# Picks of the relative values as transposes into the score ring, summed by VectorE, with the final sum on GpSimd

## Chip, cores and metric

One core of one Trainium2 chip. The metric is the device time of one execution in microseconds (us), the median of the runs shown.

## What is computed

A layer: layer norm, then attention with relative position tables beside a mixture of experts, both added to the input. The change lies in the attention, for 2 batches of 2048 tokens, 16 heads of 16 dimensions (32 pairs of batch and head, all called heads below):

```python
rel_k = relative_k[rel_pos]          # rel_pos = j - i + 255, taken as numpy takes an index
rel_v = relative_v[rel_pos]
scores = einsum('bhld,bhrd->bhlr', Q, K) * scale + einsum('bhld,lrd->bhlr', Q, rel_k)
attn = softmax(scores)
out = einsum('bhlr,bhrd->bhld', attn, V) + einsum('bhlr,lrd->bhld', attn, rel_v)
```

The last term, the **relative values**, is what the change touches: for each query the probabilities of its near keys times a row of `relative_v` that depends on the distance alone.

## The kernel before

Three phases follow each other: `project` (layer norm and the projections), `attend` (attention) and `mix` (output projection and experts). `attend` handles one **unit** per step: 128 queries of one head against 2048 keys, so 16 units a head and 512 units in all. It is a software pipeline written out by hand: at step k every engine runs its part of several units, each a fixed lag behind (`LAG_S` = 3 for the scores, `LAG_X` = 5 for the turned scores and the exponentials, `LAG_PV` = 6 for the values), and each engine goes through its instructions in the written order, held by semaphores.

Names for what follows. In a step TensorE (PE) does, in this order: the turned scores of one pair of key banks (transposes of `skewed`, L938, and products, L946), two score banks (L904), two banks of relative-key products (L887, the items `rel`), a part of the relative values (L999), the values (probabilities times V, L972), then turned scores and score banks of the other pair, the maximum (L918, L919), more values and more of the relative values. VectorE (DVE) searches each score bank for its maximum (L1136, L1140), ScalarE (ACT) exponentiates (L1067) and moves the `rel` banks out (L1059); DVE and ACT cast probabilities to fp16 (L1160, L1075), and GpSimd (POOL) subtracts to get the low halves (L851, `low_part`, three of four banks; DVE does the fourth, L1168).

Scores, relative-key products and the maximum share a **ring of four PSUM banks**. `bank_items(k)` lists the seven items of a step in the order in which they take banks, and `wait_bank` makes PE wait until the reader of the item four places earlier is done with its bank.

Eight units, a **half** of a head, share the relative values. `rel_values` builds, over eight steps, sums in which the 16 output dimensions stand in 128 PSUM partitions with eight shifts of the query; `mask_values` (L1193, DVE) writes them masked to `rel_out`. At step k = 8h + 21 (`LAG_SEL`), as the last thing of PE's step, `pick_values` (L1014) multiplies the eight 128x128 fp32 blocks of `rel_out` by a constant `pick` of 16 columns, which turns them and adds the eight shifts at once, into part of PSUM bank 6 (`s_ps`). At the start of the next step DVE's `output` adds `o_sum` (L1201) and multiplies by `inv_sum` (L1204), and `read_out` (L1179, L1180) fetches the next half's sums from the other part of bank 6 (`o_ps`). SP stores the result six steps later.

A pick falls on k mod 16 = 5 or 13; **even picks** (5) and **odd picks** (13) alternate. GpSimd also splits V for the next head (`v_part`, L836 to L840, two calls in each of the steps k mod 16 = 7 to 10, behind that step's low parts), so these steps come two to five after an even pick. The step of a pick is called K below, the next ones K+1, K+2 and so on.

Of the kernel before, what the change touches and what calls it, by code (L numbers as in the profile page):

```python
# [27 lines left out]
ALU = mybir.AluOpType  # L28
# [89 lines left out]
LAG_O = LAG_SEL + 1  # L118
# [73 lines left out]
def project(nc, hbm, keep):  # L192

    with ExitStack() as ctx:
# [165 lines left out]
        def _(pool):  # L360
            ident, pick, shift_mask = keep["ident"], keep["pick"], keep["shift_mask"]
# [8 lines left out]
            for j in range(SHIFTS):  # L370

                if j:
                    pool.wait_ge(s_id, j + 2)
                nc.gpsimd.affine_select(out=pick[:, :], in_=pick[:, :], compare_op=ALU.not_equal, fill=1.0,
                                        base=-DK * j, pattern=[[-1, DK]], channel_multiplier=1).then_inc(s_id, 1)
# [3 lines left out]
            pool.wait_ge(s_id, SHIFTS + 3)  # L379
# [173 lines left out]
def attend(nc, hbm, keep):  # L553

    with ExitStack() as ctx:
# [27 lines left out]
        rel_out = sb("rel_out", [P, HALF_C, SHIFT_GROUPS, SHIFTS])  # L583
        part_max = sb("part_max", [P, 2, 8])
# [6 lines left out]
        o_ps, s_ps = psum[6][:, 0:HALF_C * VW], psum[6][:, HALF_C * VW:HALF_C * (VW + DK)]  # L591
# [29 lines left out]
        s_sel = sem("b_rel_values_picked")  # L621
# [38 lines left out]
        def wait_bank(it, kind, k, n):  # L660
# [4 lines left out]
            if i >= 0:  # L665
# [79 lines left out]
        def _(sp):  # L745
# [8 lines left out]
            def step(it, k):  # L754
# [42 lines left out]
                if i == HALF_C - 1 and h >= 0 and exists(it, h * HALF_C):  # L797
# [15 lines left out]
        def _(pool):  # L813
# [64 lines left out]
        def _(pe):  # L878
# [74 lines left out]
            def values(it, u, e):  # L953
# [52 lines left out]
            def pick_values(it, h, i):  # L1006

                if i == 0:

                    pe.wait_ge(s_rle, it * (2 * HALF_STEP) + 2 * h + 2)
                    if h:
                        pe.wait_ge(s_o, it * HALF_STEP + h)
# [3 lines left out]
                if i == HALF_C - 1:  # L1017
                    ins.then_inc(s_sel, 1)

            def step(it, k):  # L1020
# [96 lines left out]
        def _(dve):  # L1117
# [65 lines left out]
            def mask_values(it, h, part):  # L1183
# [3 lines left out]
                if part == 0 and h:  # L1187
                    dve.wait_ge(s_sel, it * HALF_STEP + h)
# [702 lines left out]
```

## Time and profile before

| | |
|---|---|
| median of 3 runs | 3481.03 us (3480.51 to 3482.59) |
| profiled execution | 3486.41 us, its span 3485.2 us |
| TensorE, granted clock in the span | 0.951 of full speed |
| busy: PE, DVE, ACT, POOL | 93%, 79%, 76%, 63% of the span |
| attention | from about 180 to 2917 us |
| from an odd pick to the next even one, and on to the next odd one | 41.53 and 43.14 us, 32 of each |

The steps repeat to within hundredths of a microsecond from head to head, so one odd and one even pick, with the steps behind them, stand for all. Rows of the trace give the start in us from the span's start, then the duration. A matmul's duration includes its way through the array: back-to-back matmuls overlap, and their pitch is read from the starts.

### The profile page before, as it was taken

Reading aid. Unit: us, or ns where it says so; the run is one execution under the profiler, and the core shown is the slowest. Engines: PE = TensorE matmul, PEld = TensorE weight load, DVE = VectorE, ACT = ScalarE, POOL = GpSimd, SP = SyncE. Lnnn points to the kernel's source line nnn. Section 1 sums busy time; section 2 is a strip of 40 time slices with the busy share of each in tenths; the row PEclk is TensorE's granted clock in tenths of the full one; section 3 lists DMA queues with packets and bytes.
Section 4 is the critical chain, followed back from the end, with each engine's and each line's share of the span. In section 5 each row is a group of like instructions: output and inputs, shape, how many; then the busy total and the mean of one; then the engine's idle time right before and its main releaser. Section 6 shows DMA issues by size and latency. Waiting matters only on the chain. (4 is left out here: it accounts for less than half of the span.)

```text
span 3485.2 us, 166713 instructions
## 1 busy us (share of the span) xinstructions
PE 3231.7 (93%) x65430; PEld 2576.3 (74%) x65430; DVE 2768.4 (79%) x7853; ACT 2633.0 (76%) x5852; POOL 2205.2 (63%) x2407
## 2 busy tenths in 40 slices
PE   7589999999999999999999999999999996999990
PEld 4357777777777777777777777777777785579980
DVE  6478888888888888888888888888888885534443
ACT  3288888888888888888888888888888883244440
POOL 0167777777777777777777777777777764700006
PEclk9779999999999999999999999999999997589995
DMA  6666666666666666666666666666666664712224
GB/s 211 227 228 213 220 218 221 218 221 221 215 222 220 222 221 223 221 221 223 219 219 221 222 222 219 224 219 222 218 218 223 219 212 161 236 53 66 64 61 143
DMA packets 356377, 701.33 MB, mean 201 GB/s; under 512 B 59545, under 2 KB 168706, under 8 KB 355346
## 3 DMA queue, kind: packets, MB, share of 16 engines
q1 hardware_dynamic: 349458, 673.92, 59.7%
q0 software_dynamic: 6144, 16.79, 1.5%
q8 instruction: 522, 8.55, 1.1%
q14 instruction: 253, 2.07, 0.2%
HBM read 343.02 MB, written 347.46 MB: 198 GB/s over the span
## 5 line engine op out<-in xcount | busy, mean ns | idle before, releaser
L851 POOL TENSOR_TENSOR pt_near<-pt_full,pt_near 128x512 f16<-128x512 f32 (+3 forms) x1984 | 1844.7, 959 | 662.9 <-DVE pt_near L1160 662.8
L1067 ACT ACTIVATE pt_full<-pb,exp_bias 128x512 f32<-128x512 f32 x2048 | 1315.1, 689 | 324.5 <-PE pb L946 240.4
L999 PEld LDWEIGHTS pb<-pt_near,table_high 128*128 128x128 f16 x18432 | 794.7, 97 | 153.4 <-issue 117.2
L999 PE MATMUL pb<-pt_near,table_high 128*128 128x64 f16 (+6 forms) x18432 | 884.7, 187 | 17.0 <-DVE rel_out L1193 16.5
L1140 DVE TENSOR_REDUCE part_max<-pb 128x1 f32<-128x512 f32 (+3 forms) x1376 | 770.5, 574 | 114.7 <-PE pb L904 114.0
L999 PE MATMUL pb<-pt_near,table_low 128*128 128x64 f16 (+6 forms) x9216 | 851.5, 187 | 0.0
L999 PEld LDWEIGHTS pb<-pt_near,table_low 128*128 128x128 f16 x9216 | 772.7, 96 | 0.1
L1136 DVE CUSTOM_DVE_ANT_0 near_sum<-pb,skewed 128x512 bf16<-128x512 f32 (+3 forms) x1216 | 675.5, 571 | 114.6 <-PE pb L904 86.2
L938 PE MATMUL pb<-ident,skewed 128*128 128x128 f32 x3840 | 625.0, 286 | 6.9 <-ACT q_max L1091 4.8
L1160 DVE CAST pt_near<-pt_full 128x512 f16<-128x512 f32 (+3 forms) x1280 | 542.4, 474 | 0.3 <-PE pb L972 0.3
L972 PE MATMUL pb<-v_head,pt_near 128*128 128x33 f16 x13440 | 501.0, 178 | 2.3 <-POOL pt_near L851 2.2
L1059 ACT COPY rel<-pb 128x384 f32<-128x384 f32 x1024 | 438.6, 487 | 36.8 <-PE pb L887 33.7
L972 PEld LDWEIGHTS pb<-v_head,pt_near 128*128 128x128 f16 x13440 | 431.3, 96 | 30.4 <-POOL pt_near L851 15.6
L938 PEld LDWEIGHTS pb<-ident,skewed 128*128 128x128 f32 x3840 | 412.0, 143 | 31.8 <-ACT q_max L1091 10.9
L1075 ACT CAST pt_near<-pt_full 128x512 f16<-128x512 f32 (+3 forms) x896 | 427.6, 528 | 0.0
L904 PE MATMUL pb<-k_stack,q_stack 48*128 48x512 f16 (+3 forms) x2592 | 404.5, 336 | 23.1 <-DVE part_max L1136 18.0
L946 PE MATMUL pb<-q_max,k_stack 50*128 50x128 f16 x8192 | 410.0, 220 | 14.1 <-ACT pt_full L1067 13.6
L946 PEld LDWEIGHTS pb<-q_max,k_stack 50*128 50x128 f16 x8192 | 232.3, 94 | 181.6 <-issue 153.1
L1471 POOL DMA_INDIRECT stage<-y_slots_scratch,slot x64 | 60.8, 950 | 365.7 <-DMA y_slots_scratch<-y_group 346.5
L1168 DVE TENSOR_TENSOR pt_far<-pt_full,pt_far 128x512 f16<-128x512 f32 (+3 forms) x416 | 278.8, 670 | 0.0
L1075 ACT CAST pt_far<-pt_full 128x512 f16<-128x512 f32 (+3 forms) x416 | 248.0, 596 | 0.0
L887 PE MATMUL pb<-rk_stack,q_stack 48*128 48x384 f16 x1024 | 170.2, 327 | 43.9 <-DMA q_stack<-planes_scratch 30.8
(183 smaller groups left out, 4087.6 us busy)
## 6 DMA issues: line engine op xcount, KB each, us to landing
skewed<-rel_scratch SPq DMA_DIRECT2D x256, 576.0 KB, 5.5
rel_scratch<-rel SPq DMA_DIRECT2D x416, 319.5 KB, 3.4
rel_scratch<-rel SPq DMA_DIRECT2D x320, 320.0 KB, 2.8
skewed<-rel_scratch SPq DMA_DIRECT2D x64, 512.0 KB, 4.5
skewed<-rel_scratch SPq DMA_DIRECT2D x64, 448.0 KB, 4.4
k_stack<-planes_scratch SPq DMA_DIRECT2D x192, 96.0 KB, 4.8
planes_scratch<-planes SPq DMA_DIRECT2D x64, 256.0 KB, 2.3
rel_scratch<-rel SPq DMA_DIRECT2D x64, 256.0 KB, 2.7
```

The lines of the kernel that those rows point to most:

```text
L851: ins = nc.gpsimd.tensor_tensor(pt_piece(c, 1, a, z, near), pt_full[e][:, (a - 4 * g) * P:(z - 4 * g) * P], pt_piece(c, 0, a, z, near), AL ...
L904: ins = nc.tensor.matmul(ps[:, a - bank * CH:z - bank * CH], q_stack[b][tile_rows(tile), c * P:(c + 1) * P], k_stack[b][tile_rows(tile), k ...
L938: nc.tensor.matmul(x_ps[e % 2][:, (blk - 4 * g) * P:(blk - 4 * g + 1) * P], skewed[u % 4][:, col:col + P], keep["ident"][:, :], is_transpo ...
L946: ins = nc.tensor.matmul(x_ps[e % 2][:, i * P:(i + 1) * P], k_stack[b][tile_rows(tile, STACK + 2), kind_of(c, blk), col:col + P], q_max[u ...
L972: ins = nc.tensor.matmul(o_ps[:, i * VW:(i + 1) * VW], src[:, cols], rhs, start=(blk == 0 and part == 0), stop=(blk == NB - 1 and part == 1))
L999: ins = nc.tensor.matmul(acc[:, c0:c1, :], keep[table][:, w:w + P], pt_near[half][:, part, c0:c1, d - M_LO, a * SHIFTS:(a + 1) * SHIFTS], ...
L1059: nc.scalar.copy(rel[k % 2][:, n * half:(n + 1) * half], bank_of("rel", k, n)[:, 0:half]).then_inc(s_ge, 1)
L1067: nc.scalar.activation(pt_full[e][:, :], x_ps[e % 2][:, :], ACT.Exp, bias=exp_bias[:, 0:1]).then_inc(s_exp, 1)
L1075: ins = nc.scalar.copy(pt_piece(c, 0, a, z, near), pt_full[e][:, (a - 4 * g) * P:(z - 4 * g) * P])
L1136: ins = nc.vector.tensor_tensor_reduce(out=near_sum[:, col:col + z - a], in0=src, in1=skewed[k % 4][:, col:col + z - a], scale=1.0, scalar ...
L1140: ins = nc.vector.tensor_reduce(best, src, axis=AX.X, op=ALU.max)
L1160: ins = nc.vector.tensor_copy(pt_piece(c, 0, a, z, near), pt_full[e][:, (a - 4 * g) * P:(z - 4 * g) * P])
```

## The change

`pick_values` no longer multiplies by `pick`: it transposes the eight blocks of `rel_out` against the identity, four into each of two banks of the ring, which enters the items `("pick", ..., 0)` and `("pick", ..., 1)` behind the seven of the step K. DVE's new `sum_values`, at the start of step K+1, adds the eight shifts with two `tensor_reduce` of 128x512 to 128x64 each into `rel_sum` (SBUF). The final addition and multiplication move to GpSimd's new `output`, one step later (K+2), between that step's low parts and its `v_part`. The store by SP is issued two steps after that (K+4, before: K+8). PE's `values` no longer waits for `s_o`. The constant `pick` and its nine GpSimd instructions at the program's start go.

```diff
-LAG_O = LAG_SEL + 1
+LAG_O = LAG_SEL + 2
+PICK_BANKS = 2
+PICK_C = HALF_C // PICK_BANKS
...
-            ("scores", k - LAG_S, 1), ("scores", k - LAG_S, 3), ("max", k - LAG_A, 0)]
+            ("scores", k - LAG_S, 1), ("scores", k - LAG_S, 3), ("max", k - LAG_A, 0)] + \
+        [("pick", k - LAG_SEL, n) for n in range(PICK_BANKS) if (k - LAG_SEL) % HALF_C == 0]
...
+                elif last == "pick":
+                    nc.tensor.wait_ge(s_rp, PICK_BANKS * (u // HALF_C) + m + 1)
...
-                if i == HALF_C - 1 and h >= 0 and exists(it, h * HALF_C):
+                if i == 2 and h >= 0 and exists(it, h * HALF_C):
...
+            def output(it, h):
+                pool.wait_ge(s_rp, PICK_BANKS * (h + 1))
+                pool.wait_ge(s_or, it * HALF_STEP + h + 1)
...
+                nc.gpsimd.tensor_tensor(out[h % 2][:, :, :], rel_sum[h % 2][:, :, :], o_sum[h % 2][:, :, :],
+                                        ALU.add).then_inc(s_o1, 1)
+                pool.wait_ge(s_o1, it * HALF_STEP + h + 1)
+                nc.gpsimd.tensor_tensor(out[h % 2][:, :, :], out[h % 2][:, :, :],
+                                        inv_sum[h % 2][:, :, :].to_broadcast([P, HALF_C, DK]), ALU.mult).then_inc(s_o, 1)
...
-                    if u >= 2 * HALF_C:
-                        pe.wait_ge(s_o, it * HALF_STEP + u // HALF_C - 1)
...
-                ins = nc.tensor.matmul(s_ps[:, i * DK:(i + 1) * DK],
-                                       rel_out[:, i, :, :].rearrange("p a b -> p (a b)"), keep["pick"][:, :],
-                                       start=True, stop=True)
...
+                wait_bank(it, "pick", h * HALF_C, n)
+                for i in range(PICK_C):
+                    ins = nc.tensor.transpose(bank_of("pick", h * HALF_C, n)[:, i * P:(i + 1) * P],
+                                              rel_out[:, PICK_C * n + i, :, :].rearrange("p a b -> p (a b)"), keep["ident"][:, :])
+                ins.then_inc(s_sel, 1)
...
-            def output(it, h):
+            def sum_values(it, h, n):
...
+                src = bank_of("pick", h * HALF_C, n)[:, :].rearrange("p (c s d) -> p c d s", c=PICK_C, s=SHIFTS)
+                nc.vector.tensor_reduce(rel_sum[h % 2][:, PICK_C * n:PICK_C * (n + 1), :], src,
+                                        axis=AX.X, op=ALU.add).then_inc(s_rp, 1)
```

On PE, around an odd pick (the 20th of the program), the order before; names in brackets are the semaphores waited for (`b_rel_on_chip`: ACT has moved a `rel` bank out; `b_scores_searched`: DVE has searched a score bank; `b_q_max`: ACT has read the maximum):

```order
L1014 MATMUL pb<-pick_dim,rel_out 128x16 [waits b_out,b_rel_values_on_chip]
L1014 MATMUL pb<-pick_dim,rel_out 128x16 x7
L938 MATMUL pb<-ident,skewed 128x128 [waits b_exp,b_q_max]
L938 MATMUL pb<-ident,skewed 128x128 [waits b_exp]
L938 MATMUL pb<-ident,skewed 128x128 x3
L946 MATMUL pb<-q_max,k_stack 128x128 x8
L904 MATMUL pb<-k_stack,q_stack 128x512 [waits b_rel_on_chip]
L904 MATMUL pb<-k_stack,q_stack 128x512 [waits b_scores_searched]
L887 MATMUL pb<-rk_stack,q_stack 128x384 [waits b_scores_searched]
L887 MATMUL pb<-rk_stack,q_stack 128x384 [waits b_q_max]
```

and the same place now (line numbers of the changed kernel: L1026 the picks, L952 for L938, L960 for L946, L918 for L904, L901 for L887):

```order
L1026 MATMUL pb<-ident,rel_out 128x128 [waits b_rel_on_chip,b_rel_values_on_chip]
L1026 MATMUL pb<-ident,rel_out 128x128 x3
L1026 MATMUL pb<-ident,rel_out 128x128 [waits b_scores_searched]
L1026 MATMUL pb<-ident,rel_out 128x128 x3
L952 MATMUL pb<-ident,skewed 128x128 [waits b_exp,b_q_max]
L952 MATMUL pb<-ident,skewed 128x128 [waits b_exp]
L952 MATMUL pb<-ident,skewed 128x128 x3
L960 MATMUL pb<-q_max,k_stack 128x128 x8
L918 MATMUL pb<-k_stack,q_stack 128x512 [waits b_scores_searched]
L918 MATMUL pb<-k_stack,q_stack 128x512 [waits b_q_max]
L901 MATMUL pb<-rk_stack,q_stack 128x384 [waits b_rel_values_summed] x2
```

The two relative-key products of step K+1 now take the banks of the two pick items, and wait each for one of DVE's sums. On DVE, at the same pick, before:

```order
L1150 TENSOR_REDUCE neg_max<-part_max 128x1 [waits b_max_turned,b_scores_searched]
L1152 TENSOR_REDUCE max_parts<-part_max 128x2
L1201 TENSOR_TENSOR pb<-pb,o_sum 128x128 [waits b_out_stored1,b_out_read,b_rel_values_picked]
L1204 TENSOR_TENSOR out<-pb,inv_sum 128x128 [waits b_out_steps]
L1179 RECIPROCAL inv_sum<-pb 128x8 [waits b_out,b_pt_used]
L1180 TENSOR_REDUCE o_sum<-pb 128x128
L1140 TENSOR_REDUCE part_max<-pb 128x1 [waits b_scores0,b_skewed3]
```

and now:

```order
L1160 TENSOR_REDUCE neg_max<-part_max 128x1 [waits b_max_turned,b_scores_searched]
L1162 TENSOR_REDUCE max_parts<-part_max 128x2
L1211 TENSOR_REDUCE rel_sum<-pb 128x64 [waits b_out,b_rel_values_turned] x2
L1189 RECIPROCAL inv_sum<-pb 128x8 [waits b_out,b_pt_used]
L1190 TENSOR_REDUCE o_sum<-pb 128x128
L1150 TENSOR_REDUCE part_max<-pb 128x1 [waits b_scores0,b_skewed3]
```

Two sums stand where the two 128x128 operations stood; each waits for its own bank of transposes. On GpSimd, two steps after an even pick (the low parts of step K+2, then the first two `v_part` of the next head), before:

```order
L851 TENSOR_TENSOR pt_near<-pt_full,pt_near 128x512 [waits b_high_vector] x2
L851 TENSOR_TENSOR pt_near<-pt_full,pt_near 128x128 [waits b_high_scalar]
L851 TENSOR_TENSOR pt_near<-pt_full,pt_near 128x384
L838 CAST v_head<-v_in 128x16x16 [waits b_v_in0,b_pt_used]
L840 TENSOR_TENSOR v_head<-v_in,v_head 128x16x16 [waits b_v_parts]
L851 TENSOR_TENSOR pt_near<-pt_full,pt_near 128x512 [waits b_high_vector] x2
```

and now:

```order
L850 TENSOR_TENSOR pt_near<-pt_full,pt_near 128x128 [waits b_high_scalar]
L850 TENSOR_TENSOR pt_near<-pt_full,pt_near 128x384
L861 TENSOR_TENSOR out<-rel_sum,o_sum 128x128 [waits b_out_stored0,b_out_read,b_rel_values_summed]
L864 TENSOR_TENSOR out<-out,inv_sum 128x128 [waits b_out_steps]
L837 CAST v_head<-v_in 128x16x16 [waits b_v_in0,b_pt_used]
L839 TENSOR_TENSOR v_head<-v_in,v_head 128x16x16 [waits b_v_parts]
L850 TENSOR_TENSOR pt_near<-pt_full,pt_near 128x512 [waits b_high_vector] x2
```

The two operations of `output` stand ahead of the splitting of V and of the low parts of step K+3.

## Rows read from the trace of the kernel before

**Rows 1.** Busy time by engine in two stretches: odd to even pick, even to odd.

```profile
core 0: us, PE busy (x) PEld busy (x) DVE busy (x) ACT busy (x) POOL busy (x), PEclk, DMA share, GB/s
1504.94:1546.47 41.53, 41.12 (x975) 33.17 (x970) 35.95 (x114) 37.40 (x88) 28.72 (x32) 1.00 0.59 188
1546.47:1589.61 43.14, 41.60 (x968) 33.43 (x965) 39.60 (x110) 37.26 (x84) 35.10 (x40) 1.00 0.76 251
```

**Rows 2.** PE in order of time, from an odd pick: start, duration, line, operation.

```profile
1504.94 1.94 PE L1014 MATMUL pb<-pick_dim,rel_out 128*128 128x16 f32 x16
1506.73 0.74 PE L938 MATMUL pb<-ident,skewed 128*128 128x128 f32 x5
1507.40 0.40 PE L946 MATMUL pb<-q_max,k_stack 50*128 50x128 f16 x8
...
1507.85 0.32 PE L887 MATMUL pb<-rk_stack,q_stack 48*128 48x384 f16 x2
```

**Rows 3.** The same view: eight fp32 transposes in a row, in `project`.

```profile
29.20 1.07 PE L514 MATMUL pa<-ident,xn 128*128 128x128 f32 x8
```

**Rows 4.** One line's instructions, duration in ns min/median/max: single fp32 transposes.

```profile
L514 PE MATMUL pa<-ident,xn x64: 272/273/445, 11.0 to 124.0; 128*128 128x128 f32 x64
```

**Rows 5.** DVE in order of time around the odd pick; in brackets idle before and releaser.

```profile
1505.90 0.16 DVE L1152 TENSOR_REDUCE max_parts<-part_max 128x2 bf16<-128x10 f32 x1
1506.91 0.30 DVE L1201 TENSOR_TENSOR pb<-pb,o_sum 128x128 f32<-128x128 f32 x1 [0.85 <-PE pb L1014]
1507.25 0.29 DVE L1204 TENSOR_TENSOR out<-pb,inv_sum 128x128 f32<-128x128 f32 x1
1507.46 0.20 DVE L1179 RECIPROCAL inv_sum<-pb 128x8 f32<-128x8 f32 x1
1507.57 0.37 DVE L1180 TENSOR_REDUCE o_sum<-pb 128x128 f32<-128x256 f32 x1
1508.15 0.69 DVE L1140 TENSOR_REDUCE part_max<-pb 128x1 f32<-128x512 f32 x1 [0.21 <-PE pb L904]
1508.76 0.68 DVE L1136 CUSTOM_DVE_ANT_0 near_sum<-pb,skewed 128x512 bf16<-128x512 f32 x1
```

**Rows 6.** The view of Rows 2 from an even pick: PE.

```profile
1546.47 1.94 PE L1014 MATMUL pb<-pick_dim,rel_out 128*128 128x16 f32 x16
...
1549.28 0.32 PE L887 MATMUL pb<-rk_stack,q_stack 48*128 48x384 f16 x2
```

**Rows 7.** The view of Rows 5 around the even pick: DVE.

```profile
1546.75 0.16 DVE L1152 TENSOR_REDUCE max_parts<-part_max 128x2 bf16<-128x10 f32 x1
1548.44 0.30 DVE L1201 TENSOR_TENSOR pb<-pb,o_sum 128x128 f32<-128x128 f32 x1 [1.53 <-PE pb L1014]
...
1549.61 0.69 DVE L1136 CUSTOM_DVE_ANT_0 near_sum<-pb,skewed 128x512 bf16<-128x512 f32 x1
```

**Rows 8.** GpSimd in order of time, low parts of step K+2 of the odd pick.

```profile
1515.44 3.45 POOL L851 TENSOR_TENSOR pt_near<-pt_full,pt_near 128x512 f16<-128x512 f32 x3 [1.25 <-DVE pt_near L1160]
```

**Rows 9.** GpSimd in order of time, from step K+2 of the even pick to K+6.

```profile
1556.59 3.59 POOL L851 TENSOR_TENSOR pt_near<-pt_full,pt_near 128x512 f16<-128x512 f32 x4 [1.15 <-DVE pt_near L1160]
1560.13 0.87 POOL L838 CAST v_head<-v_in 128x256 f16<-128x256 f32 x1
...
1579.48 2.42 POOL L851 TENSOR_TENSOR pt_near<-pt_full,pt_near 128x128 f16<-128x128 f32 x3 [0.36 <-DVE pt_near L1160]
```

**Rows 10.** Groups by shape, GpSimd, 300 to 2880 us: count | busy us, mean ns.

```profile
L851 POOL TENSOR_TENSOR pt_near<-pt_full,pt_near 128x128 f16<-128x128 f32 x305 | 134.7, 442 | 53.0 <-DVE pt_near L1160 53.0
```

**Rows 11.** The view of Rows 4 for a GpSimd addition with a broadcast operand.

```profile
L836 POOL TENSOR_TENSOR v_full<-v_in,rv_lo x32: 723/1181/1190, 176.7 to 2752.1; 128x256 f32<-128x256 f32 x32
```

**Rows 12.** ACT in order of time, step K+6 of the even pick.

```profile
1575.33 0.69 ACT L1067 ACTIVATE pt_full<-pb,exp_bias 128x512 f32<-128x512 f32 x1 [0.43 <-POOL pt_near L851]
```

**Rows 13.** PE in order of time, steps K+6 and K+7 of the even pick.

```profile
1576.39 0.40 PE L946 MATMUL pb<-q_max,k_stack 50*128 50x128 f16 x8
...
1580.00 0.39 PE L904 MATMUL pb<-k_stack,q_stack 48*128 48x512 f16 x3 [0.57 <-DVE part_max L1136]
```

More of the change, by code:

```diff
@@ L360, in _ @@
         def _(pool):
-            ident, pick, shift_mask = keep["ident"], keep["pick"], keep["shift_mask"]
+            ident, shift_mask = keep["ident"], keep["shift_mask"]
             nc.gpsimd.memset(keep["blank"][:, :], 0.0).then_inc(s_id, 1)
@@ L364, in _ @@
             nc.gpsimd.memset(ident[:, :], 0.0).then_inc(s_pre, 1)
-            nc.gpsimd.memset(pick[:, :], 0.0).then_inc(s_pre, 1)
             nc.gpsimd.memset(shift_mask[:, :], 1.0).then_inc(s_pre, 1)
-            pool.wait_ge(s_pre, 3)
+            pool.wait_ge(s_pre, 2)
             nc.gpsimd.affine_select(out=ident[:, :], in_=ident[:, :], compare_op=ALU.not_equal,
                                     fill=1.0, base=0, pattern=[[-1, P]], channel_multiplier=1).then_inc(s_id, 1)
[L370 to L375, printed above, removed]
             nc.gpsimd.affine_select(out=shift_mask[:, :], in_=shift_mask[:, :], compare_op=ALU.is_ge, fill=0.0,
                                     base=-DK * (SHIFTS - 1), pattern=[[DK, SHIFTS]], channel_multiplier=1).then_inc(s_id, 1)
-            pool.wait_ge(s_id, SHIFTS + 3)
+            pool.wait_ge(s_id, 3)
             nc.gpsimd.affine_select(out=shift_mask[:, :], in_=shift_mask[:, :], compare_op=ALU.is_ge, fill=0.0,
@@ L499, in _ @@
         def _(pe):
-            pe.wait_ge(s_id, SHIFTS + 4)
+            pe.wait_ge(s_id, 4)
             pe.wait_ge(s_w, 16 * weights)
@@ L583, in attend @@
         rel_out = sb("rel_out", [P, HALF_C, SHIFT_GROUPS, SHIFTS])
+        rel_sum = [sb(f"rel_sum{i}", [P, HALF_C, DK]) for i in range(2)]
         part_max = sb("part_max", [P, 2, 8])
@@ L860, in step @@
                         low_part(it, u, e)
+                h, j = half_at(k, LAG_O)
+                if j == 0 and h >= 0 and exists(it, h * HALF_C):
+                    output(it, h)
                 if V0 <= k % NB < V0 + len(V_STAGES) // 2 and exists(it, (k // NB + 1) * NB):
@@ L1044, in step @@
                 if h >= 0 and j == 0 and exists(it, h * HALF_C):
-                    for i in range(HALF_C):
-                        pick_values(it, h, i)
+                    for n in range(PICK_BANKS):
+                        pick_values(it, h, n)
             pipeline(pe, step)
@@ L1193, in mask_values @@
                 nc.vector.tensor_tensor(dst, src, mask.to_broadcast([P, half_a, HALF_C, SHIFTS]), ALU.mult).then_inc(s_rle, 1)
-            def output(it, h):
-                dve.wait_ge(s_sel, it * HALF_STEP + h + 1)
-                dve.wait_ge(s_or, it * HALF_STEP + h + 1)
+            def sum_values(it, h, n):
+                dve.wait_ge(s_sel, PICK_BANKS * h + n + 1)
                 if h >= 2:
-                    dve.wait_ge(s_ow[h % 2], it * (16 * HALF_STEP // 2) + 16 * (h // 2))
-                nc.vector.tensor_tensor(s_ps.rearrange("p (c n) -> p c n", c=HALF_C), s_ps.rearrange("p (c n) -> p c n", c=HALF_C),
-                                        o_sum[h % 2][:, :, :], ALU.add).then_inc(s_o1, 1)
-                dve.wait_ge(s_o1, it * HALF_STEP + h + 1)
-                nc.vector.tensor_tensor(out[h % 2][:, :, :], s_ps.rearrange("p (c n) -> p c n", c=HALF_C),
-                                        inv_sum[h % 2][:, :, :].to_broadcast([P, HALF_C, DK]), ALU.mult).then_inc(s_o, 1)
+                    dve.wait_ge(s_o, it * HALF_STEP + h - 1)
+                src = bank_of("pick", h * HALF_C, n)[:, :].rearrange("p (c s d) -> p c d s", c=PICK_C, s=SHIFTS)
+                nc.vector.tensor_reduce(rel_sum[h % 2][:, PICK_C * n:PICK_C * (n + 1), :], src,
+                                        axis=AX.X, op=ALU.add).then_inc(s_rp, 1)
             nc.vector.memset(q_stack[0][:, :], 0.0).then_inc(s_pre, 1)
@@ L1218, in step @@
                 adding, turning = exists(it, a), exists(it, t)
-                h, j = half_at(k, LAG_O)
+                h, j = half_at(k, LAG_SEL + 1)
                 if j == 0 and h >= 0 and exists(it, h * HALF_C):
-                    output(it, h)
+                    for n in range(PICK_BANKS):
+                        sum_values(it, h, n)
                 h, j = half_at(k, LAG_PV + HALF_C)
@@ L1840, in program @@
             keep["table_low"] = sbi("table_low", [P, TABLE_N * DK], FP16)
-            keep["pick"] = sbi("pick_dim", [P, DK])
             keep["blank"] = sbi("blank", [CLEAR, D])
```

17 lines of the change are left out of this document (8 added, 9 removed).

## Prediction

> **What bounds the kernel now.** I read first the busy time by stretch. Between two odd picks the program needs 41.53 + 43.14 = 84.67 us, and 32 such pairs fill the attention. In the stretch behind the odd pick PE is busy for 41.12 of 41.53 us at full granted clock: it is the bound, and what it saves is time saved. Behind the even pick it is busy for 41.60 of 43.14 us while DVE has 39.60 and GpSimd 35.10: PE is ahead of others there now and then [rows 1]. Then I read the order of time around one pick of each sort, engine by engine. The picks hold PE for 1506.73 - 1504.94 = 1.79 us, and as long at the even pick [rows 2, 6]. DVE has nothing to do meanwhile: it waits 0.85 us at the odd pick and 1.53 us at the even one [rows 5, 7]. All times below count from the first pick's start (1504.94 odd, 1546.47 even); a shift is the new time minus the old one, and a negative shift is a gain.
>
> **PE's saving.** Sixteen fp32 passes go (eight multiplications, each recorded as two matmuls), eight transposes come. Eight fp32 transposes in a row took 1.07 us, one takes 0.273, so the pitch is (1.07 - 0.27) / 7 = 0.114 us and the eight hold PE for 0.91 us [rows 3, 4]. The five transposes behind the pick give about the same (0.67 us up to the next line, the change of line included) [rows 2]. PE saves 1.79 - 0.91 = 0.88 us a pick.
>
> **What DVE's sums take back, odd pick.** DVE is free at 1506.06, that is at 1.12 [rows 5]. A sum reads 512 fp32 elements a partition from PSUM; the search that reads as many takes 0.69 us and the next instruction starts 0.61 behind it [rows 5]. The view of `sum_values` steps by 16 elements inside; `read_out`'s reduction steps by 16 too and takes 0.37 for 256 elements, so I add nothing for that [rows 5]. The sums thus run from 1.15 to 1.84 and from 1.76 to 2.45. The first transposes of step K+1, its turned scores and scores need neither, but its two relative-key products do: they have the banks of the two picks. They started at 1507.85, that is 2.91, together (0.32 us for both) [rows 2]; 0.88 earlier is 2.03. The first finds its bank free, the second waits until about 2.50. PE stands for 0.47 us, and everything behind it there waits too: relative values, values, the other scores. **Odd pick: -0.88 + 0.47 = -0.41 us.** DVE's `read_out`, which ended at 1507.94 (3.00), now ends at about 2.93, before the values need it, and its next search starts at 2.95 where it started at 3.21. So DVE is ahead as well, by 0.26, and behind an odd pick it has 41.53 - 35.95 = 5.6 us to spare to stay so [rows 1].
>
> **Even pick.** Here DVE is free at 0.44 and the first sum waits for four transposes: 4 x 0.114 = 0.46, plus the 0.19 between PE's last pick (the next line starts at 1.78) and DVE's start at 1.97 [rows 6, 7]. The sums run from 0.65 to 1.34 and from 1.26 to 1.95; the second product was due at 2.81 - 0.88 = 1.93 and starts at about 2.00 [rows 6]. PE is ahead by 0.81 after it. DVE's first search started at 3.14 and can start at 2.5: ahead by 0.64 [rows 7].
>
> **GpSimd's part of that.** The added pair of operations is 128x128. One side of the price: twice the 0.44 us of the 128x128 subtraction and a hand-over between them of some 0.07, so 0.95 us [rows 10]. Other side: the fp32 addition of one shape took either 0.72 or 1.18 us, so something holds it for 0.46 us, and two held operations cost 0.95 + 0.92 = 1.9 us [rows 11]. A gain is excluded, nothing leaves GpSimd here. I take 1.2, nearer to the free price, since a held operation needs the wrong neighbour on DVE and there are only two. Behind the odd pick this is free: GpSimd has idled 1.25 us each step [rows 8]. Behind the even pick it isn't. From 1556.59 on GpSimd works without a pause, low parts and the splitting of V in turn, up to a gap of 0.36 us at 1579.48 [rows 9]. That chain starts 0.64 earlier, with DVE, gets 1.2 us longer, and its low parts in steps K+3 to K+6 so come 0.56 later than before. ACT already waits for them: the exponential at 1575.33 had waited 0.43 us and ended at 1576.02, 0.37 ahead of the turned scores that need it at 1576.39 [rows 12, 13]. A delay of 0.56 leaves PE 0.19 to 0.25 late at that point, all of its 0.81 gone. In the next step PE had waited 0.57 us for DVE [rows 13]; DVE, which was held up less, is still some 0.2 to 0.3 ahead, so PE waits less there and leaves with that. **Even pick: -0.25 us**, with -0.81 (all hidden) and +0.1 as the ends.
>
> A word on what may hold GpSimd: the Trainium skill, page "SBUF — State Buffer", section "Who interferes with whom", says that VectorE and GpSimd share one pair of ports under an exclusive lock, and that a VectorE instruction with two inputs from SBUF, or a cast in a two-port mode, shuts out a GpSimd instruction that reads SBUF for its whole length, while a `tensor_reduce` never does. The two levels of rows 11 agree with a lock. By that rule the new sums lengthen nothing on GpSimd, but the two new GpSimd operations, which stand beside DVE's subtraction and casts, would both be held, the dear end of 1.9 us.
>
> **Edits that cost nothing.** The picks wait for ring banks (ACT's last copy of `rel`, DVE's search of bank 1), both read in the same step before the picks begin; the next scores wait for DVE's last search, done at 0.86 or earlier, where PE needs it at 1.8. PE's wait for `s_o` goes, but the wait for `read_out` that stands before it was the later one. SP's store moves four steps forward, where GpSimd has been done for over a step, so nothing of SP's queue stands behind it for long. The nine GpSimd instructions at the start end long before PE's first transpose, which waits for other things. Once, at the end of the attention, the chain pick, sums, two GpSimd operations is about 0.3 us longer than pick and two DVE operations.
>
> **The sum.** 32 x (0.41 + 0.25) = 21.1 us less, 0.3 us more at the end: 20.8 us. The profiled execution took 3486.41 us, 5.4 above the median of the runs; from it 3465.6, from the median 3481.03 - 20.8 = **3460 us**. I give it for the median.
>
> **Rivals.** (a) GpSimd's extra work finds room, say the held operations come out short: then the even pick keeps its 0.81, and 32 x 1.22 = 39 us go: 3442. For it: PE, DVE and ACT all move forward together; against it: the unbroken chain of rows 9. (b) Both GpSimd operations are held: 1.9 us put the low parts 1.26 late, PE 0.9 late at 1576.39, and 0.57 of wait gives back only part: the even pick loses about 0.3, the odd one's 0.41 hardly outweighs it: 32 x 0.11 = 3.5 us, 3477. This is also what the rule of the page above makes of it. (c) Slower: the sums. They stand ahead of PE's relative-key products, so each 0.1 us more a sum is 0.2 us of PE. With a length S the second sum ends at 1.1 + 2S (odd) and 0.6 + 2S (even) against 2.03 and 1.93; the two waits eat PE's 1.76 us a pair when S is about 0.95. With twice 0.69, if the stepping view costs double, PE loses 0.97 and 0.55 us a pair: 32 x 1.5 = 49 us, 3530. Against it stands `read_out`'s 0.37 us with the same step. (d) The change does not do what it says to the time: in both stretches another engine's chain turns out to set the pace and the saving becomes idle time of PE, within a few us of 3481. Against it: 0.41 us of idle PE in 41.53.
>
> **How the numbers follow.** Forecast as reckoned 0.58, (a) 0.18, (b) 0.12, (c) 0.06, (d) 0.06. A measurement of this kernel can tell about 0.2%, 7 us, from no change. Faster: forecast and (a), and half of (b): 0.83. Same: the other half of (b) and part of (d): 0.10. Slower: (c) and a little of (d): 0.07. Range: from odd -0.5 with even -0.81 (42 us less, 3439) to odd -0.3 with even +0.1 (6.4 us less, 3474); it leaves out (c), (d) and most of (b).
>
> **What would show it.** PE's picks at about 0.9 us; in step K+1 PE waiting before a relative-key product for DVE's sum, near 0.5 us at odd picks and under 0.1 at even ones; the sums at 0.69 us each; the two GpSimd operations at about 0.45 to 0.6 each; behind even picks longer waits of ACT for GpSimd in steps K+4 to K+6 and 42.9 us from an even pick to the odd one, 41.1 from an odd pick to the even one. The prediction fails if the sums last over 0.9 us, if PE waits for the products at even picks too, or if GpSimd's chain hides its addition.

## Result and profile after

The changed kernel takes 3467.91 us (median of 6 runs, 3463.60 to 3472.96) against 3480.53 us of the kernel before (6 runs): a ratio of 0.9963, 95% interval 0.9950 to 0.9976, or 12.6 us less. 20.8 us were forecast, to 3460, in a range of 3439 to 3474. Repeated later beside other kernels it took 3464.40 us, 0.9950 (0.9936 to 0.9963). The profiled execution is one of the quicker ones, 3465.44 us, with a span of 3463.7.

Line numbers move: L1026 are the picks, L952 stands for L938, L960 for L946, L918 for L904, L901 for L887, L1011 for L999, L984 for L972, L850 for L851, L1077 for L1067, L1101 for L1091, L1211 are the sums, L861 and L864 GpSimd's final sum. The busy time of the changed kernel by stretch, odd pick to even pick and on to the next odd one, to be held against [rows 1]:

```profile
core 0: us, PE busy (x) PEld busy (x) DVE busy (x) ACT busy (x) POOL busy (x), PEclk, DMA share, GB/s
1580.88:1621.96 41.08, 40.60 (x965) 32.36 (x962) 36.67 (x114) 37.36 (x88) 29.54 (x34) 1.00 0.60 190
1537.72:1580.88 43.16, 41.24 (x961) 32.71 (x957) 40.58 (x110) 37.40 (x84) 35.95 (x42) 1.00 0.77 251
```

The stretch behind an odd pick fell from 41.53 to 41.08 us; in eight of 31 it is about 40.73. The one behind an even pick stayed: 43.14 before, 43.16 or 43.42 now. From the first pick to the last the profile took 2640.99 us before and takes 2624.36 now, 16.6 us less or 0.53 a pair on the mean. PE at the odd pick (start, duration, line, operation), against [rows 2]:

```profile
1580.88 1.07 PE L1026 MATMUL pb<-ident,rel_out 128*128 128x128 f32 x8
1581.79 0.71 PE L952 MATMUL pb<-ident,skewed 128*128 128x128 f32 x5
...
1582.88 0.70 PE L901 MATMUL pb<-rk_stack,q_stack 48*128 48x384 f16 x2
```

The picks hold PE for 1581.79 - 1580.88 = 0.91 us instead of 1.79. But the two relative-key products, which took 0.32 us together, now take 0.70: the second stands for a sum. DVE at the same pick:

```profile
1581.84 0.16 DVE L1162 TENSOR_REDUCE max_parts<-part_max 128x2 bf16<-128x10 f32 x1
1581.91 1.28 DVE L1211 TENSOR_REDUCE rel_sum<-pb 128x64 f32<-128x512 f32 x2
...
1583.51 0.68 DVE L1150 TENSOR_REDUCE part_max<-pb 128x1 f32<-128x512 f32 x1
```

The sums run from 1.03 to 2.31 after the pick's start, and PE's weight loads wait for them (waits from 300 to 2880 us: us in total, times, longest):

```profile
PEld pb L901 <- DVE rel_sum L1211: 16.3, 49, 0.5
```

Of the 49 waits, 19 are at odd picks, nearly all of 0.48 us at the weight load; there PE's next work starts 2.63 us after the pick, where it starts at 2.28 when there is no wait, so PE loses 0.35. The other 30 are at even picks, each of 0.24 us at the weight load, of which PE loses about 0.1.

Behind the even pick, GpSimd's chain of [rows 9], from step K+2 on:

```profile
1546.93 3.59 POOL L850 TENSOR_TENSOR pt_near<-pt_full,pt_near 128x512 f16<-128x512 f32 x4 [1.11 <-DVE pt_near L1170]
1550.49 0.90 POOL L861 TENSOR_TENSOR out<-rel_sum,o_sum 128x128 f32<-128x128 f32 x1
1551.47 0.47 POOL L864 TENSOR_TENSOR out<-out,inv_sum 128x128 f32<-128x128 f32 x1
1551.88 0.61 POOL L837 CAST v_head<-v_in 128x256 f16<-128x256 f32 x1
...
1570.74 2.42 POOL L850 TENSOR_TENSOR pt_near<-pt_full,pt_near 128x128 f16<-128x128 f32 x3 [0.36 <-DVE pt_near L1170]
```

The chain starts 9.21 us after the pick (1546.93 - 1537.72) where it started at 10.12: 0.91 earlier, about what PE saved. Its pause of 0.36 us ends 33.02 us after the pick (1570.74 - 1537.72); before, 1579.48 - 1546.47 = 33.01. The final sum has used up the lead to the hundredth. PE's lead goes with it (steps K+5 and K+6, then ACT there):

```profile
1558.80 0.66 PE L952 MATMUL pb<-ident,skewed 128*128 128x128 f32 x4 [0.17 <-ACT q_max L1101]
...
1564.16 0.77 PE L952 MATMUL pb<-ident,skewed 128*128 128x128 f32 x5 [0.17 <-ACT q_max L1101]
...
1571.27 0.39 PE L918 MATMUL pb<-k_stack,q_stack 48*128 48x512 f16 x3 [0.57 <-DVE part_max L1146]
```

```profile
1560.98 0.69 ACT L1077 ACTIVATE pt_full<-pb,exp_bias 128x512 f32<-128x512 f32 x1 [0.43 <-POOL pt_near L850]
1562.69 1.26 ACT L1077 ACTIVATE pt_full<-pb,exp_bias 128x512 f32<-128x512 f32 x2
1563.84 0.27 ACT L1101 CAST q_max<-pb 128x128 f16<-128x128 f32 x1
```

ACT's exponential waits for a low part, the copy of `q_max` stands further back in ACT's queue, and PE's next step waits for that copy. Before, PE hardly waited for it (the same waits, kernel before and changed kernel):

```profile
PE pb L938 <- ACT q_max L1091: 0.5, 3, 0.2
PE pb L952 <- ACT q_max L1101: 14.3, 84, 0.5
```

The wait of 0.57 us for DVE in step K+7 is as long as before [rows 13]. DVE's subtraction at the end of step K+6 shows why (GpSimd's low parts of that step, then DVE; first the kernel before, then the changed one):

```profile
1572.78 3.58 POOL L851 TENSOR_TENSOR pt_near<-pt_full,pt_near 128x512 f16<-128x512 f32 x3
1575.85 1.05 DVE L1168 TENSOR_TENSOR pt_far<-pt_full,pt_far 128x512 f16<-128x512 f32 x1
...
1564.23 3.40 POOL L850 TENSOR_TENSOR pt_near<-pt_full,pt_near 128x512 f16<-128x512 f32 x3
1566.98 1.20 DVE L1178 TENSOR_TENSOR pt_far<-pt_full,pt_far 128x512 f16<-128x512 f32 x1
```

Counted from the pick, DVE's subtraction starts 0.12 us earlier than before (29.26 against 29.38), but lasts 0.15 longer. In both it ends 0.54 to 0.55 us behind the last of these low parts, and so it does in each of 30 heads of either trace. DVE's lead ends there, and what DVE does in step K+7 keeps time with GpSimd's chain.

### The profile page after: what moved, and what is told of

Same layout as the page of the kernel before. It is cut to its first block and busy times, and to the rows that moved or that the text cites. A ratio compares the mean times of both kernels' runs of the same rounds, so it can differ in the third digit from the quotient of the medians.

```text
span 3463.7 us, 165894 instructions
## 1 busy us (share of the span) xinstructions
PE 3194.2 (92%) x64918; PEld 2524.8 (73%) x64918; DVE 2813.3 (81%) x7853; ACT 2634.6 (76%) x5852; POOL 2262.5 (65%) x2526
## 5 line engine op out<-in xcount | busy, mean ns | idle before, releaser
L850 POOL TENSOR_TENSOR pt_near<-pt_full,pt_near 128x512 f16<-128x512 f32 (+3 forms) x1984 | 1857.7, 965 | 583.8 <-DVE pt_near L1170 583.8
L1077 ACT ACTIVATE pt_full<-pb,exp_bias 128x512 f32<-128x512 f32 x2048 | 1313.5, 688 | 305.7 <-PE pb L960 183.9
L1011 PEld LDWEIGHTS pb<-pt_near,table_high 128*128 128x128 f16 x18432 | 794.6, 97 | 145.1 <-issue 106.4
L1011 PE MATMUL pb<-pt_near,table_high 128*128 128x64 f16 (+6 forms) x18432 | 884.8, 187 | 15.7 <-DVE rel_out L1203 14.6
L1011 PE MATMUL pb<-pt_near,table_low 128*128 128x64 f16 (+6 forms) x9216 | 851.4, 187 | 0.0
L1011 PEld LDWEIGHTS pb<-pt_near,table_low 128*128 128x128 f16 x9216 | 772.7, 97 | 0.0
L1146 DVE CUSTOM_DVE_ANT_0 near_sum<-pb,skewed 128x512 bf16<-128x512 f32 (+3 forms) x1216 | 675.6, 571 | 109.4 <-PE pb L918 85.0
L952 PE MATMUL pb<-ident,skewed 128*128 128x128 f32 x3840 | 621.6, 285 | 20.5 <-ACT q_max L1101 19.2
L1170 DVE CAST pt_near<-pt_full 128x512 f16<-128x512 f32 (+3 forms) x1280 | 532.3, 466 | 0.3 <-PE pb L984 0.3
L984 PE MATMUL pb<-v_head,pt_near 128*128 128x33 f16 x13440 | 507.2, 178 | 9.1 <-POOL pt_near L850 5.5
L984 PEld LDWEIGHTS pb<-v_head,pt_near 128*128 128x128 f16 x13440 | 431.6, 96 | 48.3 <-POOL pt_near L850 31.0
L952 PEld LDWEIGHTS pb<-ident,skewed 128*128 128x128 f32 x3840 | 409.0, 141 | 49.0 <-ACT q_max L1101 32.2
L918 PE MATMUL pb<-k_stack,q_stack 48*128 48x512 f16 (+3 forms) x2592 | 402.0, 336 | 24.3 <-DVE part_max L1146 18.0
L960 PE MATMUL pb<-q_max,k_stack 50*128 50x128 f16 x8192 | 409.8, 220 | 15.6 <-ACT pt_full L1077 13.6
L960 PEld LDWEIGHTS pb<-q_max,k_stack 50*128 50x128 f16 x8192 | 232.5, 95 | 183.9 <-issue 137.9
L1178 DVE TENSOR_TENSOR pt_far<-pt_full,pt_far 128x512 f16<-128x512 f32 (+3 forms) x416 | 293.8, 706 | 0.0
L901 PE MATMUL pb<-rk_stack,q_stack 48*128 48x384 f16 x1024 | 179.9, 326 | 39.2 <-DMA q_stack<-planes_scratch 30.5
```

The source lines that it names most:

```text
L850: ins = nc.gpsimd.tensor_tensor(pt_piece(c, 1, a, z, near), pt_full[e][:, (a - 4 * g) * P:(z - 4 * g) * P], pt_piece(c, 0, a, z, near), AL ...
L918: ins = nc.tensor.matmul(ps[:, a - bank * CH:z - bank * CH], q_stack[b][tile_rows(tile), c * P:(c + 1) * P], k_stack[b][tile_rows(tile), k ...
L952: nc.tensor.matmul(x_ps[e % 2][:, (blk - 4 * g) * P:(blk - 4 * g + 1) * P], skewed[u % 4][:, col:col + P], keep["ident"][:, :], is_transpo ...
L960: ins = nc.tensor.matmul(x_ps[e % 2][:, i * P:(i + 1) * P], k_stack[b][tile_rows(tile, STACK + 2), kind_of(c, blk), col:col + P], q_max[u ...
L984: ins = nc.tensor.matmul(o_ps[:, i * VW:(i + 1) * VW], src[:, cols], rhs, start=(blk == 0 and part == 0), stop=(blk == NB - 1 and part == 1))
L1011: ins = nc.tensor.matmul(acc[:, c0:c1, :], keep[table][:, w:w + P], pt_near[half][:, part, c0:c1, d - M_LO, a * SHIFTS:(a + 1) * SHIFTS], ...
```

## Experiments

All on the changed kernel. Theory A: the odd pick loses what PE waits for the second sum, and the even pick loses to GpSimd's final sum, which delays the low parts. The rivals put the even pick's loss on DVE's longer work (B), or say that GpSimd's operations cost wherever they stand (C). Below, "even" and "odd" are the most frequent lengths of the two stretches in the profile; ratios are against the kernel before.

**GpSimd's final sum on two elements.** The multiplication is changed in the same way, and the rest of `out` stays zero.

```diff
-nc.gpsimd.tensor_tensor(out[h % 2][:, :, :], rel_sum[h % 2][:, :, :], o_sum[h % 2][:, :, :],
+nc.gpsimd.tensor_tensor(out[h % 2][:, 0:1, 0:2], rel_sum[h % 2][:, 0:1, 0:2], o_sum[h % 2][:, 0:1, 0:2],
```

> GpSimd's two final operations are cut to one column block of two elements each (the rest of the attention output is left at zero); every wait and the order stay. Theory A (GpSimd's added 1.4 us of work behind the even pick, 0.90 + 0.47 in the trace, delays its low parts and eats PE's saving there): the stretch from an even pick to the odd one falls from 43.2 to 43.4 us to 42.4 to 42.7, the other one stays at 41.1, the time falls by 18 to 28 us against the changed kernel, to 3440 to 3450. Theory B (VectorE, which got 0.79 us more work a pick and is nearly full behind the even pick, eats it): the stretch stays at 43.2 and the time within 5 us of 3468.

3447.05 us, 0.9904 (0.9889 to 0.9919); even 42.73, odd 41.00. The time fell by 17 to 21 us against the changed kernel, the even stretch by 0.43, at the lower edge of what A has. The small operations still take much of GpSimd's time:

```profile
1540.84 0.64 POOL L862 TENSOR_TENSOR out<-rel_sum,o_sum 128x2 f32<-128x2 f32 x1
1541.56 0.26 POOL L865 TENSOR_TENSOR out<-out,inv_sum 128x2 f32<-128x2 f32 x1
1541.76 0.61 POOL L838 CAST v_head<-v_in 128x256 f16<-128x256 f32 x1
```

The splitting of V begins 0.92 us behind the start of the addition, in the changed kernel 1.39 (1551.88 - 1550.49). So 0.47 us were taken away, and 0.43 of it came out of the stretch. DVE's work was untouched, so B as the whole cause falls.

**The final sum in step K+7.**

```diff
-LAG_O = LAG_SEL + 2
+LAG_O = LAG_SEL + 7
```

> The whole final sum stays on GpSimd, but in step K+7 instead of K+2, behind the splitting of V, where GpSimd waits for VectorE. Theory A: as with the small operations, 42.4 to 42.7 us behind the even pick and 3440 to 3450 us. Theory B: no change, 3463 to 3473. Theory C (GpSimd's additions cost wherever they stand, because they hold VectorE's casts back): half of the gain at most, 3455 to 3463.

3453.81 us, 0.9920 (0.9907 to 0.9934); even 42.31, odd 41.49. The even stretch gave back 0.85 us, a little more than A expected. The odd stretch paid 0.41 for it, so the sum came out between A and C. GpSimd's chain in this kernel (even pick at 1530.93, odd pick at 1573.24):

```profile
1540.14 3.59 POOL L850 TENSOR_TENSOR pt_near<-pt_full,pt_near 128x512 f16<-128x512 f32 x4 [1.11 <-DVE pt_near L1170]
...
1563.01 2.41 POOL L850 TENSOR_TENSOR pt_near<-pt_full,pt_near 128x128 f16<-128x128 f32 x3 [0.36 <-DVE pt_near L1170]
...
1570.54 0.45 POOL L861 TENSOR_TENSOR out<-rel_sum,o_sum 128x128 f32<-128x128 f32 x1
1571.07 0.73 POOL L864 TENSOR_TENSOR out<-out,inv_sum 128x128 f32<-128x128 f32 x1
1572.30 1.30 POOL L850 TENSOR_TENSOR pt_near<-pt_full,pt_near 128x256 f16<-128x256 f32 x2 [0.50 <-DVE pt_near L1170]
```

The chain starts at 9.21 again, and its pause ends at 32.08 instead of 33.02: the lead is kept, and PE's waits for `q_max` are down to 0.4 us from 14.3. But K+7 of an even pick is the step ahead of an odd pick; there the final sum now runs into that pick's own low parts and casts, and DVE comes to the sums later (1.28 after the pick's start instead of 1.03), so PE waits longer for them.

**The products behind the relative values, in step K+1.**

```diff
+behind = first and j == 1
-if pair == 0 and exists(it, k):
+if pair == 0 and exists(it, k) and not behind:
     rel_products(it, k)
 if pair == 0 and first:
     for quarter in range(first):
         rel_values(it, h, j, quarter)
+if pair == 0 and exists(it, k) and behind:
+    rel_products(it, k)
```

> In step K+1 alone PE does the two relative-key products behind the first two quarters of the relative values (27 matmuls, 0.9 us) instead of ahead of them, so VectorE's second sum is done before its bank is asked for. Theory A (the 0.47 us that PE waits at an odd pick is lost for good): the stretch from the odd to the even pick falls from 41.1 to 40.6 to 40.7 us, the other one stays, the time falls by 11 to 16 us, to 3452 to 3457. Rival (the wait only moves to the next thing that VectorE or ScalarE delivers, or the later copy of the products delays ScalarE): within 4 us of 3468.

3468.24 us, 0.9964 (0.9950 to 0.9977): no gain. Even 43.24 or 43.5, odd 40.90. The wait is gone, but the odd stretch gains 0.18, not the 0.35 that PE had lost, and against the odd stretches that had no wait (40.73) it loses 0.17. On the mean over the profile it is as long as in the changed kernel (41.03 and 41.04). The rival has it; where the rest of the 0.35 went is not shown.

**Both.**

> Both edits together: final sum in step K+7 and the products behind the relative values in step K+1. Theory A: the gains add up, 40.6 and 42.4 to 42.7 us a stretch, 3425 to 3437 us. If the two losses share one limit (VectorE), no more than the better of the two alone.

3445.14 us, 0.9897 (0.9882 to 0.9912); even 42.40, odd 41.13. Here the order of the products is worth 0.36 us in the odd stretch, since the late final sum had made the wait longer, and 0.27 a pair, as the even one grew by 0.09. Better than either alone, 8 us short of what A expected.

**Final sums nine steps behind an even pick and three behind an odd one.** The order of the products as above.

```diff
+FINAL_LAGS = (LAG_SEL + 9, LAG_SEL + 3)
-h, j = half_at(k, LAG_O)
-if j == 0 and h >= 0 and exists(it, h * HALF_C):
-    output(it, h)
+for parity, lag in enumerate(FINAL_LAGS):
+    h, j = half_at(k, lag)
+    if j == 0 and h >= 0 and h % 2 == parity and exists(it, h * HALF_C):
+        output(it, h)
```

`o_sum` and `inv_sum` get four buffers instead of two (`h % 4`), and SP's store follows the same two lags.

> Products behind the relative values in step K+1, as before in this study, and GpSimd's final sum of an even pick nine steps after it, that of an odd pick three steps after it, both in steps in which GpSimd waits for VectorE; o_sum and inv_sum have four buffers for it. Theory A (a final sum costs only where GpSimd has no idle time, or where it runs into the step of a pick, as it did with both in step K+7, where the odd stretch rose to 41.5 us): even stretch 42.3, odd 40.6 to 40.9 us, 3430 to 3440 us. Rival (GpSimd's additions hold VectorE's casts wherever they stand): odd stretch 41.1 or more, 3445 or more.

3432.74 us, 0.9856 (0.9841 to 0.9871): the fastest kernel of this study, 48 us under the kernel before. By stretch, odd then even, and GpSimd behind the odd pick:

```profile
1482.01:1522.82 40.81, 40.39 (x965) 32.41 (x962) 37.29 (x114) 37.43 (x88) 30.73 (x36) 1.00 0.62 193
1522.82:1565.12 42.30, 40.79 (x960) 32.62 (x957) 40.20 (x110) 37.32 (x84) 35.09 (x40) 1.00 0.78 254
```

```profile
1490.63 0.45 POOL L863 TENSOR_TENSOR out<-rel_sum,o_sum 128x128 f32<-128x128 f32 x1
1491.16 0.73 POOL L866 TENSOR_TENSOR out<-out,inv_sum 128x128 f32<-128x128 f32 x1
1492.32 3.46 POOL L852 TENSOR_TENSOR pt_near<-pt_full,pt_near 128x512 f16<-128x512 f32 x3 [0.43 <-DVE pt_near L1176]
...
1500.44 0.46 POOL L863 TENSOR_TENSOR out<-rel_sum,o_sum 128x128 f32<-128x128 f32 x1
1500.97 0.46 POOL L866 TENSOR_TENSOR out<-out,inv_sum 128x128 f32<-128x128 f32 x1
1502.20 3.59 POOL L852 TENSOR_TENSOR pt_near<-pt_full,pt_near 128x512 f16<-128x512 f32 x4 [0.77 <-DVE pt_near L1176]
```

GpSimd still waits behind both final sums (0.43 and 0.77 us), so they do not make the low parts late here. The rival falls, since the time and the odd stretch lie where A has them: what costs is the place. Against the kernel before the even stretch gains 0.84 us and the odd one 0.71.

**The final sum back on VectorE, in step K+2.**

```diff
-    nc.gpsimd.tensor_tensor(out[h % 2][:, :, :], rel_sum[h % 2][:, :, :], o_sum[h % 2][:, :, :],
...
+    nc.vector.tensor_tensor(out[h % 2][:, :, :], rel_sum[h % 2][:, :, :], o_sum[h % 2][:, :, :],
```

> The GpSimd part alone undone: the final addition and multiplication go back to VectorE, at the start of step K+2, from rel_sum. Theory A (the even stretch is set by VectorE and GpSimd together, which hold each other up, and the final sum costs there on either engine): even stretch 42.6 to 43.2 us, odd 41.1; 3450 to 3468 us. Rival B (VectorE's load is the limit there): even stretch above 43.4, 3472 or more. Rival C (only GpSimd's is): as with the small GpSimd operations, 42.7 or less and 3447 or less.

3488.46 us, 1.0021 (1.0012 to 1.0030): slower than the kernel before. Even 43.6, odd 41.57; B's numbers. The load counts for more than B thought, as the durations in ns (min/median/max) show:

```profile
L1205 DVE TENSOR_TENSOR out<-rel_sum,o_sum x64: 281/833/898, 281.0 to 2929.7; 128x128 f32<-128x128 f32 x64
L1208 DVE TENSOR_TENSOR out<-out,inv_sum x64: 291/1135/1141, 281.9 to 2930.1; 128x128 f32<-128x128 f32 x64
```

In the kernel before, the same two operations, with one input in PSUM, took 0.30 and 0.29 us [rows 5]. Here, with both inputs in SBUF, they take 0.83 and 1.14. It is GpSimd that holds them: 124 of the 128 start while a low part runs on GpSimd and end 0.15 us behind its end. The last four have no GpSimd operation beside them:

```profile
2916.29 0.28 DVE L1205 TENSOR_TENSOR out<-rel_sum,o_sum 128x128 f32<-128x128 f32 x1
2916.61 0.29 DVE L1208 TENSOR_TENSOR out<-out,inv_sum 128x128 f32<-128x128 f32 x1
```

So this run doesn't tell DVE's own share of the even stretch from what GpSimd holds up in it.

**Every transpose twice.**

```diff
-for i in range(PICK_C):
+for i in list(range(PICK_C)) * 2:
```

> Every transpose of a pick is done twice, 16 instead of 8, so TensorE's saving of 0.9 us a pick is given back and the rest of the change stays. Theory A (behind the even pick GpSimd and VectorE set the pace, so TensorE's time is free there; behind the odd pick the second sum, then due at 2.5 to 2.6 us, still ends ahead of its product or close to it, so 0.4 to 0.5 of the 0.9 us show): even stretch 43.2 to 43.4, odd 41.5 to 41.6 us; 3476 to 3484 us. Rival (TensorE bounds both stretches): both 0.9 us longer, 3520 or more.

3512.91 us, 1.0091 (1.0077 to 1.0105); even 44.03, odd 41.58. Odd as expected (+0.50). Even not: it is 0.87 longer, nearly all of the 0.9 us. PE's time at the even pick isn't free. DVE there (even pick at 1559.77):

```profile
1560.87 0.69 DVE L1211 TENSOR_REDUCE rel_sum<-pb 128x64 f32<-128x512 f32 x1 [0.66 <-PE pb L1026]
1561.75 0.69 DVE L1211 TENSOR_REDUCE rel_sum<-pb 128x64 f32<-128x512 f32 x1 [0.18 <-PE pb L1026]
...
1562.87 0.69 DVE L1146 CUSTOM_DVE_ANT_0 near_sum<-pb,skewed 128x512 bf16<-128x512 f32 x1
```

DVE waits for the transposes at both banks, and its first search starts 3.10 us after the pick instead of 2.28. GpSimd's chain starts at 10.07 instead of 9.21, and its pause ends at 33.88 instead of 33.02. The pick stands at the head of the chain over DVE and GpSimd that sets the even stretch, so time saved there moves the whole chain. The even stretch of the change is then a sum of two terms: 43.14 before, less 0.87 for PE's saving, plus the 0.85 that the run in step K+7 gives for the final sum, is 43.12; 43.16 or 43.42 were measured.

**The changed kernel again.**

> The changed kernel itself, on the same chip as the three above: 3463 to 3473 us, stretches of 43.2 to 43.4 and 40.7 to 41.1 us.

3464.40 us; even 43.17, odd 41.08, as expected.

**The copy of the maximum ahead of the last exponential, on ScalarE.**

```diff
     exponentials(it, k - LAG_X, 2)
-    exponentials(it, k - LAG_X, 3)
 if exists(it, k - LAG_A):
     query_rows(it, k - LAG_A)
+if turning:
+    exponentials(it, k - LAG_X, 3)
```

> The changed kernel, but ScalarE copies the maximum rows out (q_max, read by TensorE's next turned scores) between its third and fourth exponential instead of behind the fourth. Theory D (behind the even pick GpSimd's late low parts reach TensorE through ScalarE's queue: exponential waits for the low part, the q_max copy stands behind it, and TensorE's next step waits 0.17 us for the copy in three steps): the waits for q_max go, the even stretch falls from 43.2 to 42.7 to 43.0 us, the time by 5 to 15 us against the changed kernel, to 3450 to 3460. Rival (the late low parts reach TensorE on more than one way, the exponentials themselves and VectorE's casts first): no waits for q_max, but the stretch within 0.1 us and the time within 4 us of the changed kernel.

3464.93 us, 0.9954 (0.9941 to 0.9968): no change. The waits for `q_max` are gone, and the even stretch is 42.99 to 43.0, 0.17 shorter; the odd one is 41.35, 0.27 longer. The low parts now hold PE at other places (waits from 300 to 2860 us; `L918` waited 17.1 us for L1146 in the changed kernel):

```profile
PE pb L918 <- DVE part_max L1147: 26.5, 30, 0.9
...
PE pb L984 <- POOL pt_near L850: 6.4, 29, 0.4
```

The even stretch is within what D has, the time within what the rival has: D's path exists but is not the only one. The same order on the fastest kernel:

> The fastest kernel so far (final sums nine and three steps after the pick, products behind the relative values, 3433 us) with the same order on ScalarE. Its TensorE has hardly any wait for q_max left, so theory D expects no more than 3 us either way: 3430 to 3436. If the later fourth exponential delays VectorE's or GpSimd's casts, slower by 5 us or more.

3436.52 us, 0.9873 (0.9858 to 0.9888): even 42.16, odd 41.17. That is 0.14 less and 0.35 more than without it, and the time 4 us more, just above what D has; the two intervals overlap.

**Sums over half of the shifts.**

```diff
-.rearrange("p (c s d) -> p c d s", c=PICK_C, s=SHIFTS)
+.rearrange("p (c s d) -> p c d s", c=PICK_C, s=SHIFTS)[:, :, :, 0:SHIFTS // 2]
```

> VectorE's two sums add only four of the eight shifts (128x256 read instead of 128x512; half of the relative values is left out), everything else as in the changed kernel. Theory A (TensorE's wait at odd picks is the length of the sums, 0.69 us each; at 0.37 to 0.42 the second ends at 1.8 to 1.9, ahead of its product): no wait for rel_sum at odd picks, odd stretch 40.7 instead of 41.1 us, even stretch 42.9 to 43.2 since GpSimd's chain stays; 3448 to 3460 us. Rival (VectorE's load sets the even stretch): even stretch under 42.7 as well, below 3445.

3457.37 us, 0.9929 (0.9915 to 0.9942); odd 40.70, even 43.15 to 43.4. A in each number:

```profile
L1211 DVE TENSOR_REDUCE rel_sum<-pb x128: 412/425/426, 272.4 to 2892.3; 128x64 f32<-128x256 f32 x128
```

With 0.26 us less a sum the odd pick has no wait. The even stretch stays, though DVE has 0.51 us less to do; its first search behind the even pick at 1535.13 now waits for PE's scores:

```profile
1537.36 0.69 DVE L1146 CUSTOM_DVE_ANT_0 near_sum<-pb,skewed 128x512 bf16<-128x512 f32 x1 [0.29 <-PE pb L918]
```

It starts 2.23 us after the pick instead of 2.28, since PE stands close behind DVE there, and GpSimd's chain starts where it did. So the odd loss is the sums' length, and the even loss is not what DVE got to do at the pick.

## Why the prediction was right and wrong

The time fell, by 12.6 us where 20.8 were forecast. The odd pick's term came out, the even pick's did not.

- **PE's saving: right.** 0.91 us for eight transposes, 0.88 saved, measured as reckoned.
- **Sums, odd pick: right in kind, two sizes off.** The sums take 0.69 us each, without a surcharge for the step of 16, and PE waits for the second. The sums start at 1.03 and not 1.15, so PE loses 0.35 us and not 0.47. But where there is no wait, the stretch is 0.80 shorter and not 0.88. It moved by -0.45 (-0.41 forecast): the two misses nearly cancel, and that is luck. In 12 of 31 heads there was no wait: at 1497.00 DVE was free 0.6 us after the pick, not 1.1 as at 1580.88, because a 128x128 cast before it took 0.22 us and not 0.72. The run with half sums shows the wait as their length.
- **Even pick, the sums.** PE waits for the products at even picks too, which the prediction had named as a sign that it fails. It loses about 0.1 us by it; 0.07 had been reckoned.
- **Even pick, the lead: mis-sized.** "That chain starts 0.64 earlier, with DVE" was 0.91: DVE's first search starts 2.28 us after the pick and not 2.5.
- **Even pick, GpSimd's price: mis-sized the other way.** 1.2 us were taken; the two operations hold GpSimd from 1550.49 to 1551.94, 1.45 us, one of them held. But the chain got only 0.92 longer, because the operations behind them met DVE at other moments. Three of V's splitting took 0.27 us less each (0.61, 0.91, 0.85 us instead of 0.87, 1.17 and 1.12), three low parts 0.18 to 0.19 less, and two low parts 0.45 more. So the low parts came not 0.56 later but at the same time as before.
- **Even pick, what is left: this step failed.** With low parts that are on time, the slack that was counted (0.37 us at the turned scores, 0.57 before DVE's bank in K+7) should have left PE ahead. The prediction said that DVE "is still some 0.2 to 0.3 ahead, so PE waits less there". It isn't: DVE's subtraction ahead of that bank ends 0.54 to 0.55 us behind GpSimd's low part, early or not, so the wait in K+7 is 0.57 us as before; and PE's steps before it hang on ACT's copy of `q_max`, behind an exponential that waits for a low part. Forecast -0.25, measured 0.0 to +0.3. Where DVE, ACT and PE all come back to the same GpSimd chain, the slack of a single wait was no reserve. That the chain is the cause is shown by the runs on the final sum: 0.47 us less of it gave 0.43, and another place for all of it 0.85. Which wait carries it is not one: with the copy moved ahead, others took its place.
- **The rivals.** (a) fell with the even pick. (b) had the result nearest to it for the even pick, by another way: one operation was held, not two. By the rule of the Trainium skill, page "SBUF — State Buffer", section "Who interferes with whom", as the prediction uses it, both would have been: the trace agrees for the first (0.90 us beside 0.45 at odd picks), not for the second (0.47). (c) did not occur; its turning point is at sums of 1.0 us by its own terms, not 0.95. (d) holds for the even stretch alone, where GpSimd's chain sets the pace.
- **The sum.** The runs show a gain of 0.45 us (0.80 in eight heads) at odd picks, and at even picks nothing or a loss of 0.3. The odd pick carries all of it, and the forecast of 20.8 us is too large by the even pick's term.

What stays open is what decides between the two lengths of the even stretch, 43.16 and 43.42 us. The trace shows where they part: in 11 of the 12 longer ones a 128x256 low part of step K+3 takes 1.20 us instead of 0.67, and GpSimd's pause ends 0.27 later. Why it is held in these heads was not tried.

## What to carry to other kernels

Work that is moved to an engine with idle time on average costs where that engine has none: look at the stretch, and give the work a step in which the engine waits. Here the same two operations, 1.4 us of GpSimd, cost 0.85 us a head two steps behind the even pick; nine steps behind it GpSimd had time to spare for them. When a constant multiplication that also sums is split into a transpose and a sum, the sum becomes a new link for whoever takes the bank next; shorten it or let the bank's next user come later. And before counting a wait's slack as a reserve, follow what else hangs on the same producer.

## What had not been expected of the hardware

New was that a longer GpSimd chain can also pay back: it met DVE at other moments, and six later operations of it were 0.18 to 0.27 us shorter each, while two were 0.45 longer.
